# Four row buffers in place of two for folding the weights of a gated attention block's projections

## The chip, the cores and the metric

The kernel runs on one core of a Trainium2 chip. The metric is the device time of one execution in microseconds; of several executions the median is taken.

## The reference, cut to what matters

The block computes a cross attention with a gate and then a routed bias layer with a gate, for 32 sequences of 128 tokens and a model width of 1024:

```python
def proj(x, W, bias):
    y = x @ W.T + bias
    y = y.reshape(b, s, H, dk, M)                   # H = 16, dk = 16, M = 4
    return jnp.transpose(y, (0, 2, 1, 3, 4))
def interfere(x):
    return x + 0.1 * amp[0] * jnp.einsum('bhsdi,hij->bhsdj', x, interference)
qh, kh, vh = interfere(proj(q, Wq, bq)), interfere(proj(k, Wk, bk)), interfere(proj(v, Wv, bv))
scores = jnp.einsum('bhqdm,bhkdm->bhqkm', qh, kh) / math.sqrt(dk)
out = jnp.einsum('bhqkm,bhkdm->bhqdm', jax.nn.softmax(scores, axis=3), vh)
...
x = x + jnp.tanh(g_xattn[0]) * xattn(_layernorm(x), ctx, ctx, ...)
x = x + jnp.tanh(g_ffn[0]) * ffn(_layernorm(x), ...)
```

Here q is the normalised x, and k and v are the context. `interfere` mixes the four columns of each group of four in the projection's output. As it is linear, it can be multiplied into the weights once, before any token is projected; this is called folding here.

## The kernel before

The program is a row of stages, each a block of its own that all engines enter and leave together: the constants (among them `k.C`, eight 128x128 mixing matrices), the projection of the context to k and v (`projection_stage` with the tag `kv`), the projection of x to q (the same function, tag `q`), the output weights, and the attention with everything after it. The projections write their results to DRAM scratch, and the attention stage reads them from there.

A projection stage has three parts. First the **folding**: the weights come in rows of 128x1024 (512 KB), eight rows for each matrix, so `WT` is 16 rows in the kv stage (Wk, then Wv) and 8 in the q stage. Each row makes two blocks. For a block, PE multiplies four 128x128 pieces of the row with `k.C` into one of two PSUM banks `pT` (line 405; the trace has two records for each of these f32 matmuls, so 16 for a row), ACT copies the bank into the upper part of the weights `w_hi` (line 263), and DVE subtracts that from the bank to get the rest, `w_lo` (line 318). Then the biases are mixed (lines 411 and 414, copied out in lines 321 and 324), and then the loop over groups of tokens follows: load, transpose (line 432), three passes of matmuls (lines 445 and 455), results out.

What sets the order in the folding are semaphores written by hand. SP issues every DMA of the stage, in this order: the biases, the weight rows (line 203), the first activation tiles (line 214), and then loads and stores of the loop. A weight row goes to one of two of the activation tiles, `x[n % 2]`, and from the third row on SP waits for the count `folded`:

```python
for n in range(WT):
    if n >= 2:
        sp.wait_ge(folded, 2 * (n - 1))
    r = n % KC
    sp.dma_start(x[n % 2][:, :], ws[n // KC][r * P:(r + 1) * P, :]).then_inc(rows_in[n % 2], 16)
sp.wait_ge(folded, 2 * WT)
```

`folded` is raised by PE at the end of each block, so row n is issued when row n-2 has been multiplied. PE waits for `rows_in` ahead of a row and, from the third block on, for `fold_lo` of the block two before, which DVE raises when it has read the bank (lines 400 to 402). ACT waits for `folded` and DVE for `fold_hi` (lines 262 and 317).

The kv stage takes groups of two token tiles (`XR` is 2), so it has two tiles `x`, and two tiles `st_n` of the same size in which its v results are gathered (line 373) for the store in line 227. The q stage takes groups of four and has four tiles `x`; before PE's first transpose there, DVE and POOL normalise the tile (`norm`, lines 327 to 341).

Of the kernel before, what the change touches and what calls it, by code (L numbers as in the profile page):

```python
# [17 lines left out]
ACT = mybir.ActivationFunctionType  # L18
AX = mybir.AxisListType

P = 128
# [4 lines left out]
KC = D // P  # L26
# [99 lines left out]
def projection_stage(nc, k, tag, src, group, normalise, scale, w_t, b_t, out_hi, out_lo, w_n=None, b_n=None, out_n=None):  # L126
# [5 lines left out]
    ws = [w_t] + ([w_n] if w_n is not None else [])  # L132
    nw = len(ws)
    natural = w_n is not None
    halves = D // BANK
    CH = BANK // P
    outs = KC + (tiles * halves if natural else 0)
    OB = 4
    XR = tiles
    assert outs % OB == 0 and XR >= 2  # L140

    next_tile = {KC - 1 - tiles + t: t for t in range(tiles)}

    with ExitStack() as ctx:
# [3 lines left out]
        def ps(name, shape):  # L148
            return ctx.enter_context(nc.psum_tensor(f"{tag}_{name}", shape, F32))

        def sem(name):
            return nc.alloc_semaphore(f"{tag}_{name}")

        w_parts = [[sb(f"w{n}_{part}", [P, KC, D], F32R) for part in ("hi", "lo")] for n in range(nw)]
        actT = [[sb(f"actT{s}_{part}", [P, KC, group], F32R) for part in ("hi", "lo")] for s in range(2)]
        x = [sb(f"x{n}", [P, D]) for n in range(XR)]
# [7 lines left out]
        if natural:  # L164
            st_n = [sb(f"st_n{n}", [P, D]) for n in range(tiles)]
# [4 lines left out]
            rstd = sb("rstd", [P, 2, 2])  # L170
        pT = [ps(f"pT{n}", [P, CH, P]) for n in range(2)]
        pO = [ps(f"pO{n}", [P, BANK]) for n in range(OB)]

        rows_in = [sem(f"rows_in{n}") for n in range(2)]
        bias_in = sem("bias_in")
        folded = sem("folded")
        fold_hi, fold_lo = sem("fold_hi"), sem("fold_lo")
# [16 lines left out]
        @block.sync  # L194
        def _(sp):
            for n, bias in enumerate([b_t] + ([b_n] if natural else [])):
                sp.dma_start(bias_cols[:, n, :], bias.rearrange("(c p) -> p c", p=P),
                             allow_slow_non_contiguous=True).then_inc(bias_in, 16)
            for n in range(WT):
                if n >= 2:  # L200
                    sp.wait_ge(folded, 2 * (n - 1))
                r = n % KC
                sp.dma_start(x[n % 2][:, :], ws[n // KC][r * P:(r + 1) * P, :]).then_inc(rows_in[n % 2], 16)
            sp.wait_ge(folded, 2 * WT)

            def load(g, first):
                for t in range(tiles):
                    if not first:

                        if normalise:  # L210
                            sp.wait_ge(xn_done, (g - 1) * tiles + t + 1)
                        else:
                            sp.wait_ge(transposed, ((g - 1) * tiles + t + 1) * halves)
                    sp.dma_start(x[t][:, :], src[bass.ds((g * tiles + t) * P, P), :]).then_inc(x_in[t], 16)

            def step(g, last):
                if not last:
                    load(g + 1, False)
                for h in range(halves):
                    sp.wait_ge(res_out, g * outs + CH * (h + 1))  # L220
                    for st, out in ((st_hi[h], out_hi), (st_lo[h], out_lo)):
                        sp.dma_start(out[bass.ds(g * tiles, tiles), :, h * BANK:(h + 1) * BANK].rearrange("b p n -> p b n"),
                                     st[:, :, :, :].rearrange("p b c t -> p b (c t)")).then_inc(stored[h], 16)
                if natural:
                    for t in range(tiles):
                        sp.wait_ge(res_out, g * outs + KC + halves * (t + 1))
                        sp.dma_start(out_n[bass.ds((g * tiles + t) * P, P), :], st_n[t][:, :]).then_inc(stored_n[t], 16)

            load(0, True)
            step(0, False)  # L230
            step(1, False)
            with sp.Fori(1, groups // 2 - 1) as i:
                step(i * 2, False)
                step(i * 2 + 1, False)
            step(groups - 2, False)
            step(groups - 1, True)
            for h in range(halves):
                sp.wait_ge(stored[h], 32 * groups)
            if natural:
                for t in range(tiles):  # L240
                    sp.wait_ge(stored_n[t], 16 * groups)
# [15 lines left out]
        @block.scalar  # L257
        def _(act):

            for q in range(2 * WT):  # L260
                n, h = q // 2, q % 2
                act.wait_ge(folded, q + 1)
                nc.scalar.activation(w_parts[n // KC][0][:, CH * h:CH * (h + 1), (n % KC) * P:(n % KC + 1) * P],
                                     pT[q % 2][:, :, :], ACT.Copy).then_inc(fold_hi, 1)

            def act_hi(g, s, t, first):

                if not first and t == 0:
                    act.wait_ge(result, (g - 1) * outs)
                for h in range(halves):  # L270
                    act.wait_ge(transposed, (g * tiles + t) * halves + h + 1)
                    nc.scalar.activation(actT[s][0][:, CH * h:CH * (h + 1), t * P:(t + 1) * P], pT[h][:, :, :],
                                         ACT.Copy).then_inc(t_hi, 1)

            def result_hi(g, c):

                h = c // CH
                if c % CH == 0:
                    wait(act, stored[h], g * 32)
                act.wait_ge(result, g * outs + c + 1)  # L280
                nc.scalar.activation(st_hi[h][:, :, c % CH, :].bitcast(F32R),  # L281
                                     pO[c % OB][:, 0:group].rearrange("p (b t) -> p b t", t=P),
                                     ACT.Identity, bias=bias_t[:, c:c + 1]).then_inc(res_hi, 1)

            def step(g, s, early, last):
                for c in range(KC):
                    result_hi(g, c)
                    if not last and c in next_tile:
                        act_hi(g + 1, 1 - s, next_tile[c], early)

            act.wait_ge(bias_done, 1)
            for t in range(tiles):
                act_hi(0, 0, t, True)
            step(0, 0, True, False)
            step(1, 1, False, False)
            with act.Fori(1, groups // 2 - 1) as i:
                step(i * 2, 0, False, False)
                step(i * 2 + 1, 1, False, False)
            step(groups - 2, 0, False, False)
            step(groups - 1, 1, False, True)  # L300

        @block.vector
        def _(dve):
# [10 lines left out]
            for q in range(2 * WT):  # L314
                n, h = q // 2, q % 2
                at = (slice(None), slice(CH * h, CH * (h + 1)), slice((n % KC) * P, (n % KC + 1) * P))
                dve.wait_ge(fold_hi, q + 1)
                nc.vector.tensor_tensor(w_parts[n // KC][1][at], pT[q % 2][:, :, :],
                                        w_parts[n // KC][0][at].bitcast(F32), ALU.subtract).then_inc(fold_lo, 1)
            dve.wait_ge(bias_sum, 1)  # L320
            nc.vector.tensor_copy(bias_t[:, :], pO[0][:, 0:KC]).then_inc(bias_done, 1)
# [29 lines left out]
            def result_lo(g, c):  # L351
# [3 lines left out]
                nc.vector.scalar_tensor_tensor(out=st_lo[h][:, :, c % CH, :].bitcast(F32R),  # L355
                                               in0=pO[c % OB][:, 0:group].rearrange("p (b t) -> p b t", t=P),
                                               scalar=bias_t[:, c:c + 1], in1=st_hi[h][:, :, c % CH, :],
# [35 lines left out]
        def _(pe):  # L393
# [3 lines left out]
            for q in range(2 * WT):  # L397
                n, h = q // 2, q % 2
                if h == 0:
                    pe.wait_ge(rows_in[n % 2], 16 * (n // 2 + 1))  # L400
                if q >= 2:
                    pe.wait_ge(fold_lo, q - 1)
                for c in range(CH):
                    kc = CH * h + c
                    last = nc.tensor.matmul(pT[q % 2][:, c, :], x[n % 2][:, kc * P:(kc + 1) * P], k.C[:, n % KC, :],
                                            start=True, stop=True)
                last.then_inc(folded, 1)

            pe.wait_ge(bias_mixed, nw * KC)
            for c in range(KC):  # L410
                last = nc.tensor.matmul(pO[0][:, c:c + 1], bias_mix[0][:, c, :], k.ones[:, 0:1], start=True, stop=True)
            if natural:
                for h in range(halves):
                    last = nc.tensor.matmul(pO[1 + h][:, :], k.ones[:, :],
                                            bias_mix[1][:, CH * h:CH * (h + 1), :].rearrange("p c n -> p (c n)"),
                                            start=True, stop=True)
# [18 lines left out]
            def bank_free(g, j):  # L435
                if not (isinstance(g, int) and g * outs + j < OB):
                    pe.wait_ge(res_out, g * outs + j - OB + 1)
# [882 lines left out]
```

## Time and profile before

| | us |
|---|---|
| median of 3 executions | 2461.99 |
| lowest, highest | 2459.24, 2462.37 |
| the profiled execution's own time | 2455.57 |
| its span, first to last instruction | 2453.8 |
| PE matmul busy | 2311.5 |
| PE weight loads busy | 1990.0 |
| DVE busy | 1140.0 |
| ACT busy | 729.6 |
| POOL busy | 170.3 |

The profile is of one execution. Busy time is the union of an engine's instructions. In a timeline each row is an instruction, or several like it that follow each other, and in brackets stands how long its engine had been idle and which instruction or DMA released it. "SPq" is SP's queue of DMA issues; the length of such a row reaches from the first to the last issue of the row and holds SP's waits between them. The granted clock is a share of 2.4 GHz: 1.00 is 2.4 GHz and 0.50 is 1.2 GHz.

### The profile page before, as it was taken

The page shows a single profiled execution, that of the slowest core. Times are in us where ns is not written, and L with a number is a line of the kernel's source. Part 1 is how long each engine was busy: PE and PEld are TensorE (multiplying, and loading weights), DVE is VectorE, ACT ScalarE, POOL GpSimd, SP SyncE. Part 2 cuts the span into 40 slices and gives each one's busy share as a digit, 9 for nine tenths or more (in the row PEclk, how much of TensorE's full clock was granted, in tenths as well). Part 3 has the DMA queues.
Part 4 walks back from the last instruction along what each step waited for, and adds up shares of the span by engine and source line. Part 5 has one row for each costly group of instructions (what it writes and reads, how often), then busy time and mean ns, then how long its engine had stood idle before and what let it go on. Part 6 is the DMA issues. An engine that isn't in the chain of part 4 may idle for free. (4 is left out here: it accounts for less than half of the span.)

```text
span 2453.8 us, 49389 instructions
## 1 busy us (share of the span) xinstructions
PE 2311.5 (94%) x17708; PEld 1990.0 (81%) x17708; DVE 1140.0 (46%) x2462; ACT 729.6 (30%) x1476; POOL 170.3 (7%) x272
## 2 busy tenths in 40 slices
PE   5999999999999699999957999999999999999997
PEld 4899899899899578888846888888888888888885
DVE  4212112112111343443335566766666666666674
ACT  3111011011011121121122444444444444444442
POOL 0000000000000000000001111011101111111101
PEclk9999999999999889999976999999999999999998
DMA  4222222222222414333245445444444444444441
GB/s 136 87 104 86 77 106 91 77 94 94 85 94 76 139 60 171 123 118 140 100 159 130 133 136 145 142 128 144 134 145 128 145 132 147 127 145 133 145 115 53
DMA packets 196803, 289.93 MB, mean 118 GB/s; under 512 B 32560, under 2 KB 134960, under 8 KB 196720
## 3 DMA queue, kind: packets, MB, share of 16 engines
q1 hardware_dynamic: 192096, 286.39, 37.0%
q10 hardware_dynamic: 4624, 2.40, 0.4%
q8 instruction: 56, 0.92, 0.2%
q14 instruction: 27, 0.22, 0.0%
HBM read 185.92 MB, written 100.66 MB: 117 GB/s over the span
## 5 line engine op out<-in xcount | busy, mean ns | idle before, releaser
L1118 DVE TENSOR_REDUCE at_nmax<-at_pS 128x4 f32<-128x512 f32 x512 | 351.0, 686 | 215.6 <-PE at_pS L824 214.6
L980 ACT ACTIVATE at_probT<-at_pT 128x512 f32<-128x512 f32 x512 | 305.6, 597 | 332.1 <-PE at_pT L848 320.9
L848 PE MATMUL at_pT<-at_qp,at_kbd 100*128 100x128 f32 x2048 | 303.7, 271 | 1.7 <-DMA at_qp<-at_mT_lo 1.5
L848 PEld LDWEIGHTS at_pT<-at_qp,at_kbd 100*128 100x128 f32 x2048 | 277.6, 195 | 3.2 <-DMA at_qp<-at_mT_lo 2.4
L824 PE MATMUL at_pS<-at_kbd,at_qp 96*128 96x256 f32 x1024 | 242.1, 319 | 16.6 <-DMA at_kbd<-k_lo 14.3
L281 ACT ACTIVATE kv_st_hi<-kv_pO,kv_bias_t 128x256 fp32r<-128x256 f32 x128 | 60.9, 476 | 630.4 <-PE kv_pO L445 630.4
L824 PEld LDWEIGHTS at_pS<-at_kbd,at_qp 96*128 96x128 f32 x1024 | 171.5, 199 | 36.8 <-DMA at_kbd<-k_lo 15.4
L355 DVE SCALAR_TENSOR_TENSOR kv_st_lo<-kv_pO,kv_bias_t,kv_st_hi 128x256 fp32r<-128x256 f32 x128 | 62.1, 485 | 297.2 <-ACT kv_st_hi L281 297.2
L373 DVE TENSOR_TENSOR kv_st_n<-kv_pO,kv_bias_n 128x512 f32<-128x512 f32 x64 | 44.3, 692 | 299.5 <-PE kv_pO L455 299.5
L896 PE MATMUL at_pY<-wo_hi,at_att_hi 128*128 128x512 f32 x512 | 148.1, 411 | 5.3 <-DVE at_att_lo L1141 3.5
L445 PE MATMUL kv_pO<-kv_actT_hi,kv_w_hi 128*128 128x256 f32 x1024 | 146.0, 285 | 1.5 <-DVE kv_actT_lo L348 1.5
L896 PE MATMUL at_pY<-wo_hi,at_att_lo 128*128 128x512 f32 x512 | 146.6, 408 | 0.0
L896 PE MATMUL at_pY<-wo_lo,at_att_hi 128*128 128x512 f32 x512 | 146.3, 407 | 0.0
L445 PE MATMUL kv_pO<-kv_actT_hi,kv_w_lo 128*128 128x256 f32 x1024 | 143.7, 283 | 0.0
L445 PE MATMUL kv_pO<-kv_actT_lo,kv_w_hi 128*128 128x256 f32 x1024 | 143.6, 283 | 0.0
L863 PEld LDWEIGHTS at_pO<-at_probT,at_va 128*17 128x17 f32 x4096 | 102.0, 98 | 46.3 <-ACT at_probT L980 29.9
L863 PE MATMUL at_pO<-at_probT,at_va 128*17 128x128 f32 x4096 | 139.2, 277 | 0.0
L281 ACT ACTIVATE q_st_hi<-q_pO,q_bias_t 128x512 fp32r<-128x512 f32 x64 | 44.1, 689 | 306.2 <-PE q_pO L445 306.2
L445 PEld LDWEIGHTS kv_pO<-kv_actT_hi,kv_w_hi 128*128 128x128 f32 x1024 | 132.5, 191 | 2.9 <-DVE kv_actT_lo L348 1.7
L1002 ACT ACTIVATE at_outT<-at_pO 128x512 f32<-128x512 f32 x128 | 76.5, 598 | 192.4 <-PE at_pO L863 192.4
L355 DVE SCALAR_TENSOR_TENSOR q_st_lo<-q_pO,q_bias_t,q_st_hi 128x512 fp32r<-128x512 f32 x64 | 48.0, 750 | 181.6 <-ACT q_st_hi L281 181.6
L445 PE MATMUL q_pO<-q_actT_hi,q_w_hi 128*128 128x512 f32 x512 | 131.0, 398 | 1.4 <-DVE q_actT_lo L348 1.4
(135 smaller groups left out, 3687.5 us busy)
## 6 DMA issues: line engine op xcount, KB each, us to landing
at_qp<-q_hi SPq DMA_DIRECT2D x256, 128.0 KB, 2.8
at_kbd<-k_hi SPq DMA_DIRECT2D x512, 64.0 KB, 2.8
kv_x<-in_ctx_dram SPq DMA_DIRECT2D x32, 512.0 KB, 4.2
k_hi<-kv_st_hi SPq DMA_DIRECT2D x32, 512.0 KB, 2.8
k_lo<-kv_st_lo SPq DMA_DIRECT2D x32, 512.0 KB, 3.7
v_rows<-kv_st_n SPq DMA_DIRECT2D x32, 512.0 KB, 2.7
q_x<-in_x_dram SPq DMA_DIRECT2D x32, 512.0 KB, 8.1
q_hi<-q_st_hi SPq DMA_DIRECT2D x16, 1024.0 KB, 4.3
```

Of the source, the lines that this page charges most:

```text
L281: nc.scalar.activation(st_hi[h][:, :, c % CH, :].bitcast(F32R), pO[c % OB][:, 0:group].rearrange("p (b t) -> p b t", t=P), ACT.Identity, b ...
L355: nc.vector.scalar_tensor_tensor(out=st_lo[h][:, :, c % CH, :].bitcast(F32R), in0=pO[c % OB][:, 0:group].rearrange("p (b t) -> p b t", t=P ...
L373: nc.vector.tensor_tensor(st_n[t][:, h * BANK:(h + 1) * BANK], pO[j % OB][:, :], bias_n[:, h * BANK:(h + 1) * BANK], ALU.add).then_inc(res ...
L445: last = nc.tensor.matmul(pO[c % OB][:, 0:group], w_parts[0][a][:, kc, c * P:(c + 1) * P], actT[s][b][:, kc, :], start=(n == 0 and kc == 0 ...
L824: last = nc.tensor.matmul(pS[u % 2][:, 2 * j:2 * j + 2, :], qp[n][0:SR, q, c, :], kbd[n][0:SR, :, q, c, :], start=True, stop=True)
L848: last = nc.tensor.matmul(pT[u % 2][:, h, :], kbd[n][:, a, q, c, :], qp[n][:, q, c, :], start=True, stop=True)
L863: last = nc.tensor.matmul(pO[h * VW:h * VW + VC, g, :], va[s][:, u * UH + h, :], probT[u % RING][:, h, :], start=True, stop=True)
L896: last = nc.tensor.matmul(pY[:, :], att[s][a][:, kc, :], k.wo_parts[c][:, kc, h * BANK:(h + 1) * BANK], start=(n == 0), stop=(n == TERMS - 1))
L980: nc.scalar.activation(probT[u % RING][:, :, :], pT[u % 2][:, :, :], ACT.Exp).then_inc(exped, 1)
L1002: nc.scalar.activation(outT[n % 2][:, :, :], pO[:, :, :], ACT.Copy).then_inc(out_copied, 1)
L1118: nc.vector.tensor_reduce(by_head[:, half * 2:half * 2 + 2, :, c], pS[u % 2][:, :, :].rearrange("p (j a) k -> p j a k", a=2), AX.X, ALU.ma ...
```

## The change

The weight rows go through four buffers. In the kv stage these are the two tiles `x` and the two tiles `st_n`, in the q stage the four tiles `x`; there are four semaphores `rows_in`, and a row's load waits for the row four before. The PSUM banks of the folding get a name of their own, `pF`, which stands for the same two banks `pT`, and `FB` is 2.

```diff
+    RW = 4
...
-        rows_in = [sem(f"rows_in{n}") for n in range(2)]
+        pF = pT
+        FB = len(pF)
+
+        w_rows = (x + st_n if natural else x)[0:RW]
+        rows_in = [sem(f"rows_in{n}") for n in range(RW)]
...
             for n in range(WT):
-                if n >= 2:
-                    sp.wait_ge(folded, 2 * (n - 1))
+                if n >= RW:
+                    sp.wait_ge(folded, 2 * (n - RW + 1))
                 r = n % KC
-                sp.dma_start(x[n % 2][:, :], ws[n // KC][r * P:(r + 1) * P, :]).then_inc(rows_in[n % 2], 16)
+                sp.dma_start(w_rows[n % RW][:, :], ws[n // KC][r * P:(r + 1) * P, :]).then_inc(rows_in[n % RW], 16)
...
-                    pe.wait_ge(rows_in[n % 2], 16 * (n // 2 + 1))
-                if q >= 2:
-                    pe.wait_ge(fold_lo, q - 1)
+                    pe.wait_ge(rows_in[n % RW], 16 * (n // RW + 1))
+                if q >= FB:
+                    pe.wait_ge(fold_lo, q - FB + 1)
                 for c in range(CH):
                     kc = CH * h + c
-                    last = nc.tensor.matmul(pT[q % 2][:, c, :], x[n % 2][:, kc * P:(kc + 1) * P], k.C[:, n % KC, :],
+                    last = nc.tensor.matmul(pF[q % FB][:, c, :], w_rows[n % RW][:, kc * P:(kc + 1) * P], k.C[:, n % KC, :],
                                             start=True, stop=True)
```

On ACT and DVE only the name of the bank changes (lines 264 and 318). No instruction changes its place on an engine. On SP, in the kv stage, the queue of issues from the biases to the loop's first loads stood like this before (`x6` are six issues in a row, and "waits" names the semaphore):

```order
L197 DMA kv_bias_cols<-in_L_xattn_bk_dram 128x8x1
L197 DMA kv_bias_cols<-in_L_xattn_bv_dram 128x8x1
L203 DMA kv_x<-in_L_xattn_Wk_dram 128x1024 x2
L203 DMA kv_x<-in_L_xattn_Wk_dram 128x1024 [waits kv_folded] x6
L203 DMA kv_x<-in_L_xattn_Wv_dram 128x1024 [waits kv_folded] x8
L214 DMA kv_x<-in_ctx_dram 128x1024 [waits kv_folded]
L214 DMA kv_x<-in_ctx_dram 128x1024
```

The same piece of the queue after the change, in which the loads of weight rows have line 207 and those of activations line 218:

```order
L201 DMA kv_bias_cols<-in_L_xattn_bk_dram 128x8x1
L201 DMA kv_bias_cols<-in_L_xattn_bv_dram 128x8x1
L207 DMA kv_x<-in_L_xattn_Wk_dram 128x1024 x2
L207 DMA kv_st_n<-in_L_xattn_Wk_dram 128x1024 x2
L207 DMA kv_x<-in_L_xattn_Wk_dram 128x1024 [waits kv_folded] x2
L207 DMA kv_st_n<-in_L_xattn_Wk_dram 128x1024 [waits kv_folded] x2
L207 DMA kv_x<-in_L_xattn_Wv_dram 128x1024 [waits kv_folded] x2
L207 DMA kv_st_n<-in_L_xattn_Wv_dram 128x1024 [waits kv_folded] x2
L207 DMA kv_x<-in_L_xattn_Wv_dram 128x1024 [waits kv_folded] x2
L207 DMA kv_st_n<-in_L_xattn_Wv_dram 128x1024 [waits kv_folded] x2
L218 DMA kv_x<-in_ctx_dram 128x1024 [waits kv_folded]
L218 DMA kv_x<-in_ctx_dram 128x1024
```

Four loads in place of two now stand ahead of the first wait; the order of the sixteen rows and of what follows them is the same.

## Rows read from the trace of the kernel before

**Rows 1.** The page: span, and busy time of each engine.

```profile
span 2453.8 us, 49389 instructions
...
PE 2311.5 (94%) x17708; PEld 1990.0 (81%) x17708; DVE 1140.0 (46%) x2462; ACT 729.6 (30%) x1476; POOL 170.3 (7%) x272
```

**Rows 2.** Timeline of 0 to 70 us: start, length, engine, instruction, [idle before <-releaser].

```profile
14.00 22.10 SPq L203 DMA_DIRECT2D kv_x<-in_L_xattn_Wk_dram  x8
...
18.04 6.35 PE L405 MATMUL kv_pT<-C,kv_x 128*128 128x128 f32 x32 [18.04 <-DMA kv_x<-in_L_xattn_Wk_dram]
...
24.03 0.69 DVE L318 TENSOR_TENSOR kv_w_lo<-kv_pT,kv_w_hi 128x512 fp32r<-128x512 f32 x1 [0.85 <-ACT kv_w_hi L263]
...
25.06 0.69 DVE L318 TENSOR_TENSOR kv_w_lo<-kv_pT,kv_w_hi 128x512 fp32r<-128x512 f32 x1 [0.33 <-ACT kv_w_hi L263]
...
25.38 2.05 PE L405 MATMUL kv_pT<-C,kv_x 128*128 128x128 f32 x16 [0.98 <-DMA kv_x<-in_L_xattn_Wk_dram]
26.57 0.60 ACT L263 ACTIVATE kv_w_hi<-kv_pT 128x512 fp32r<-128x512 f32 x1 [1.54 <-PE kv_pT L405]
27.20 0.69 DVE L318 TENSOR_TENSOR kv_w_lo<-kv_pT,kv_w_hi 128x512 fp32r<-128x512 f32 x1 [1.45 <-ACT kv_w_hi L263]
...
28.04 2.02 PE L405 MATMUL kv_pT<-C,kv_x 128*128 128x128 f32 x16 [0.61 <-DVE kv_w_lo L318]
...
29.20 0.60 ACT L263 ACTIVATE kv_w_hi<-kv_pT 128x512 fp32r<-128x512 f32 x1 [1.14 <-PE kv_pT L405]
...
62.40 2.05 PE L405 MATMUL kv_pT<-C,kv_x 128*128 128x128 f32 x16 [0.92 <-DMA kv_x<-in_L_xattn_Wv_dram]
...
64.48 5.02 SPq L214 DMA_DIRECT2D kv_x<-in_ctx_dram  x3
...
68.04 1.10 PE L432 MATMUL kv_pT<-ident,kv_x 128*128 128x128 f32 x8
```

**Rows 3.** Waits of PE, 12 to 64 us: total us, times, longest.

```profile
PE kv_pT L405 <- DMA kv_x<-in_L_xattn_Wk_dram: 22.3, 6, 18.0
PE kv_pT L405 <- DMA kv_x<-in_L_xattn_Wv_dram: 6.6, 8, 1.1
```

**Rows 4.** Timeline of 800 to 875 us, all engines.

```profile
820.51 22.09 SPq L203 DMA_DIRECT2D q_x<-in_L_xattn_Wq_dram  x8
...
824.50 4.88 PE L405 MATMUL q_pT<-C,q_x 128*128 128x128 f32 x24 [8.31 <-DMA q_x<-in_L_xattn_Wq_dram]
...
830.04 0.69 DVE L318 TENSOR_TENSOR q_w_lo<-q_pT,q_w_hi 128x512 fp32r<-128x512 f32 x1 [0.43 <-ACT q_w_hi L263]
...
831.49 0.69 DVE L318 TENSOR_TENSOR q_w_lo<-q_pT,q_w_hi 128x512 fp32r<-128x512 f32 x1 [0.76 <-ACT q_w_hi L263]
...
831.84 2.05 PE L405 MATMUL q_pT<-C,q_x 128*128 128x128 f32 x16 [1.01 <-DMA q_x<-in_L_xattn_Wq_dram]
...
845.93 2.05 PE L405 MATMUL q_pT<-C,q_x 128*128 128x128 f32 x16 [0.75 <-DMA q_x<-in_L_xattn_Wq_dram]
...
848.01 18.82 SPq L214 DMA_DIRECT2D q_x<-in_x_dram  x8
...
851.57 1.29 DVE L332 BATCH_NORM_STATS2 q_stats<-q_x 128x6 f32<-128x512 f32 x2 [1.70 <-DMA q_x<-in_x_dram]
```

**Rows 5.** Windows: stretch, length, busy us per engine, granted clock, DMA share, GB/s.

```profile
31.00:42.00 11.00, 8.18 (x64) 7.44 (x64) 5.26 (x8) 4.64 (x8) 0.00 (x0) 1.00 0.66 193
852.00:854.00 2.00, 0.00 (x0) 0.00 (x0) 1.26 (x5) 0.00 (x0) 0.55 (x1) 0.59 0.97 361
```

**Rows 6.** The page's DMA issues: count, KB each, median us to landing.

```profile
kv_x<-in_ctx_dram SPq DMA_DIRECT2D x32, 512.0 KB, 4.2
...
q_x<-in_x_dram SPq DMA_DIRECT2D x32, 512.0 KB, 8.1
```

**Rows 7.** Windows of line 824 alone (score matmuls), columns as in rows 5.

```profile
1311.00:1336.00 25.00, 8.43 (x22) 5.88 (x22) 0.50 0.45 119
1340.00:1365.00 25.00, 6.25 (x27) 3.99 (x26) 1.00 0.54 150
```

More of the change, by code:

```diff
@@ L263, in _ @@
                 nc.scalar.activation(w_parts[n // KC][0][:, CH * h:CH * (h + 1), (n % KC) * P:(n % KC + 1) * P],
-                                     pT[q % 2][:, :, :], ACT.Copy).then_inc(fold_hi, 1)
+                                     pF[q % FB][:, :, :], ACT.Copy).then_inc(fold_hi, 1)
             def act_hi(g, s, t, first):
@@ L317, in _ @@
                 dve.wait_ge(fold_hi, q + 1)
-                nc.vector.tensor_tensor(w_parts[n // KC][1][at], pT[q % 2][:, :, :],
+                nc.vector.tensor_tensor(w_parts[n // KC][1][at], pF[q % FB][:, :, :],
                                         w_parts[n // KC][0][at].bitcast(F32), ALU.subtract).then_inc(fold_lo, 1)
```

## The prediction

> **What bounds the kernel now.** I read the page first: the span is 2453.8 us, the matmul engine is busy 94% of it [rows 1], so at most 6% can be gained from waits. The two folding phases are among the few places where PE waits. In the timeline of the first projection stage the reader is to see the sixteen weight rows go by on PE: two rows from 18.04, then one row (16 matmul records, two blocks) of 2.05 us at each start from 25.38 to 62.40 [rows 2]. That is 37.02 us for 13 periods, 2.85 us a row, so 0.80 us a row is idle. The table of waits says who ended it: nearly always the DMA of a weight row (8 times, 6.6 us, for Wv alone; the 22.3 us of Wk hold the 18.0 us before the first row) [rows 3]. The cause stands in the code: a row's buffer is one of two, its next load waits for both blocks of the row, and the load then takes 3.5 us (64.48 to 68.04 is one like it [rows 2]), against some 2.6 us of work on the other row.
>
> But a second chain runs just under the DMA. A block's PSUM bank is filled by PE, read by ACT (0.60 us), read by DVE (0.69 us), and only then filled again. At 28.04 PE was released by that chain and not by a transfer: DVE started 27.20, ended 27.89, PE went on 0.15 us later; ACT's first blocks of the two rows start at 26.57 and 29.20, 2.63 us apart [rows 2]. With two banks, which the change keeps, a row can't take less than 2.63 us.
>
> **The change, part by part.**
>
> *Four buffers.* Row n's load now waits for row n-4. From its issue to its use lie then about three rows, 7.9 us, against 3.5 us of landing; rows 2 and 3 are issued with the first two and wait for nothing. So the waits for DMA after the first row go, and the bank chain is what is late next. In the first stage the first bank would let row 2 start at 24.03 + 0.69 + 0.15 = 24.87 in place of 25.38, and the second bank is what holds it from there: DVE starts on the second block of row 1 at 25.06, ends 25.75, so PE can fill it at 25.90. Thirteen rows later that is 25.90 + 13 x 2.63 = 60.09, and the block (half of 2.05) ends at 61.11. Before, the last row ended at 62.40 + 2.05 = 64.45. **Gain 3.34 us.**
>
> In the q stage there are eight rows. DVE starts on row 1's second block at 831.49 [rows 4], ends 832.18, PE fills it at 832.33; five rows later 845.48, end 846.50. Before: 845.93 + 2.05 = 847.98. **Gain 1.48 us.** The first block of row 2 could start as soon as 831.0 (830.04 + 0.69 + 0.15 = 830.88) in place of 831.84, but this lead of 0.96 us doesn't survive: PE takes its blocks in order, and the second bank is later.
>
> *What hangs on the end of the folding.* SP issues the first activation tiles 0.03 us after the last row (64.48, 848.01), and the first use is 3.56 us later in both stages (68.04, 851.57) [rows 2, 4]. The bias matmuls lie inside that time. So the whole gain passes on to the stage's own loop, and from there, as the stages follow each other over barriers, to the end.
>
> *The head.* The first row can't come earlier, it is the same first load. Does it come later, now that three loads stand behind it and not one? Nearest rows: at 64.48 two tiles of 512 KB are loaded first, at 848.01 four, and the first is used after 3.56 us both times [rows 2, 4]. So I take 0. The other end is given under the rivals.
>
> *Edits at nothing.* In the first stage rows 2 and 3 go to the v staging tiles; these are first written by DVE after the first group's results, long after PE has read the last row. SP loses two waits a stage and gains no instruction; the loads stand in the same order in the same queue, with nothing else in it between the bias loads and the activation tiles. The names pF and FB stand for the same two banks. No engine gets an instruction more. Should the cover fail (a row landing later than 7.9 us), PE would wait for DMA again as now: no loss against before. The rate needed, 512 KB in 2.63 us, is 199 GB/s; 193 were moved at a share of 0.66 in this phase, 361 at 0.97 in another [rows 5].
>
> *Sum.* 3.34 + 1.48 = 4.82 us. The profiled execution took 2455.57 us (span and 1.8 us around it), 6.4 us less than the median of the runs, 2461.99; the phases don't depend on that, so I take the sum from the median: 2461.99 - 4.8 = **2457.2 us**, -0.196%. What a measurement of this kernel can tell from no change is about 0.2%, 4.9 us: the forecast stands on the bound itself.
>
> **Rivals.**
>
> *A. A deeper queue lengthens each landing.* A load's time grows here with what else is under way: the x tiles of the q stage land after 8.1 us at the median, those of ctx after 4.2 [rows 6], where the same tile with quiet queues took 3.56. If the first row is later by d in both stages, the gain is 4.8 - 2d, for the later rows have slack. From the rows d lies between 0 (the four tiles at 848.01) and 4.6 (8.1 - 3.5, a queue shared with stores). The middle of the low half, 1.2 us, gives 2.4 us of gain, 2459.6 us. Against it: 848.01 is the same pattern and shows none. The Trainium skill (DMA: Bandwidth & Descriptors, Latency and other measured facts) states that the HBM access time rises from 0.2 us on average to 2 us at high load and is the main part of a transfer's fixed cost. An estimate by that page would be d = 1.8 us, a gain of 1.2 us, 2460.8 us; the trace so far disagrees, 3.56 us with one and with three loads behind.
>
> *B. Slower: the four first loads share the engines evenly.* Then the first row lands with the fourth, three transfers later. At 361 GB/s one is 1.45 us, at 193 / 0.66 = 292 GB/s 1.80 us [rows 5], so d = 4.4 to 5.4 us, and the time changes by 2d - 4.8 = +4.0 to +6.0 us: 2466 to 2468 us. It decides from d = 2.4 us on. For it: all of them run on the same engines. Against it: again the four tiles of 848.01, the first of which was used while the others were still landing (361 GB/s until after 852 [rows 5]).
>
> *C. The granted clock falls elsewhere.* In the attention stage PE runs at half clock (0.50, 1.2 GHz) in 1311 to 1336, and at 1.00 (2.4 GHz) in 1340 to 1365 [rows 7]. Everything there now comes 5 us sooner, and the rise may come sooner or later against the work. Price: in 25 us at half clock 22 score matmuls were run, at full clock 27, so 0.19 us for each us of delay; the end of a PE bound wholly by its clock would be 0.5. Ten us either way are 2 to 5 us: a gain of up to 9.8 us, 2452.2, or none, 2462. That the four executions shown spread from 2455.57 to 2462.37 speaks for such a thing, and that it is as likely in the kernel before.
>
> *D. The change does nothing* if the waits were not the DMA's. The table of waits speaks against it [rows 3]; 2462. I give it nothing of its own.
>
> **How the numbers follow.** Forecast 0.72: 4.8 us, spread by the runs (2459.24 to 2462.37 before, so some 2 us in a difference) over both sides of the bound: 0.42 faster, 0.29 within, 0.01 slower. I lean to faster since the transfers' waits before vary (0.8 us at the mean of Wv's eight, 1.1 at the longest [rows 3]) and can only add to the old time. A 0.09: 0.08 within, 0.01 faster. B 0.04: 0.02 within, 0.02 slower. C 0.15: 0.08 faster, 0.05 within, 0.02 slower. Together faster 0.51, within 0.44, slower 0.05. Range: the low end is C's 2452, the high end is A with a slow set of runs, 2462.5; it leaves out B and the far ends of C.
>
> **What would show it.** Right: the rows of the first folding stand 2.63 us apart, all released by DVE; the last ends near 61.1; the q folding takes 1.5 us less from its first matmul; the first row starts again about 4.0 us after its issue; the loops and the attention stage keep their lengths. Wrong in the chain: periods other than 2.63. Wrong in the head (A, B): a first row that starts over 1 us later after its issue. C: another length of the stretch at half clock, with the folding as forecast. The forecast is wrong if the two foldings together are not 4 to 5.5 us shorter.

## The result, and the profile after

Timed in turn with the kernel before, 18 runs each, the change took 2455.52 us at the median (2448.52 to 2460.91) against 2460.97 us (2453.01 to 2465.68). The ratio is 0.9976 with a 95% interval of 0.9967 to 0.9986: faster by 0.24%, some 6 us, with an interval of 3.4 to 8.1 us.

The profiled execution took 2457.89 us, with a span of 2456.1 us. That is 2.3 us *longer* than the profiled span of before, though the change made the kernel faster. The rows show why both are so. First the folding of the kv stage, the timeline of PE after the change (row columns as in [rows 2]; the folding matmuls are at line 409 now, the bias matmuls at 415):

```profile
18.20 6.36 PE L409 MATMUL kv_pT<-C,kv_x 128*128 128x128 f32 x32 [18.20 <-DMA kv_x<-in_L_xattn_Wk_dram]
24.85 2.28 PE L409 MATMUL kv_pT<-C,kv_st_n 128*128 128x128 f32 x16 [0.29 <-DVE kv_w_lo L322]
27.48 2.22 PE L409 MATMUL kv_pT<-C,kv_st_n 128*128 128x128 f32 x16 [0.35 <-DVE kv_w_lo L322]
...
35.38 2.03 PE L409 MATMUL kv_pT<-C,kv_st_n 128*128 128x128 f32 x16 [0.54 <-DVE kv_w_lo L322]
38.02 2.02 PE L409 MATMUL kv_pT<-C,kv_st_n 128*128 128x128 f32 x16 [0.60 <-DVE kv_w_lo L322]
...
59.09 2.02 PE L409 MATMUL kv_pT<-C,kv_st_n 128*128 128x128 f32 x16 [0.61 <-DVE kv_w_lo L322]
60.95 1.84 PE L415 MATMUL kv_pO<-ones,kv_st_hi 128*128 128x1 f32 x16
```

The first row is released by its DMA, and each row from the third on by `kv_w_lo`, that is, by DVE's reading of the bank. The rows stand 2.63 us apart (24.85, 27.48, ..., 59.09 is 13 steps of 2.634). From the first folding matmul to the first bias matmul it is 60.95 - 18.20 = 42.75 us; before it was 46.25 (18.04 to 64.29). The folding is 3.50 us shorter, though it begins 0.16 us later.

SP's queue in the same stretch:

```profile
14.18 1.04 SPq L207 DMA_DIRECT2D kv_x<-in_L_xattn_Wk_dram  x2
15.26 0.91 SPq L207 DMA_DIRECT2D kv_st_n<-in_L_xattn_Wk_dram  x2
...
61.14 7.36 SPq L218 DMA_DIRECT2D kv_x<-in_ctx_dram  x4
```

Four loads go out between 14.18 and 16.17 without a wait. The first row is used 4.02 us after its issue, as before (14.00 to 18.04 in [rows 2], 4.04 us): the two loads more behind it cost it nothing. After the last row the activation tiles are issued 3.34 us sooner than in [rows 2].

The waits of PE from 12 to 61 us, to be held against [rows 3]:

```profile
PE kv_pT L409 <- DMA kv_x<-in_L_xattn_Wk_dram: 18.2, 1, 18.2
PE kv_pT L409 <- DVE kv_w_lo L322: 7.6, 14, 0.6
```

One wait for a transfer is left, the first. Of the 14 later ones each is now for DVE, 0.6 us at the longest. The loads did not get faster; two of the four groups of weight loads, 12 to 60 us (count, KB each, median us to landing):

```profile
kv_st_n<-in_L_xattn_Wk_dram SPq DMA_DIRECT2D x4, 512.0 KB, 4.6
...
kv_x<-in_L_xattn_Wv_dram SPq DMA_DIRECT2D x4, 512.0 KB, 3.6
```

The medians before were 3.5 (Wk) and 3.6 (Wv). A landing now takes as long or longer, but PE no longer waits for it.

The q stage, all engines, against [rows 4]:

```profile
821.14 4.74 PE L409 MATMUL q_pT<-C,q_x 128*128 128x128 f32 x24 [8.34 <-DMA q_x<-in_L_xattn_Wq_dram]
...
826.30 2.21 PE L409 MATMUL q_pT<-C,q_x 128*128 128x128 f32 x16 [0.42 <-DVE q_w_lo L322]
...
828.87 2.27 PE L409 MATMUL q_pT<-C,q_x 128*128 128x128 f32 x16 [0.36 <-DVE q_w_lo L322]
...
840.55 2.34 PE L409 MATMUL q_pT<-C,q_x 128*128 128x128 f32 x16 [0.23 <-DVE q_w_lo L322]
...
842.73 1.84 PE L415 MATMUL q_pO<-ones,q_st_hi 128*128 128x1 f32 x16
842.92 18.99 SPq L218 DMA_DIRECT2D q_x<-in_x_dram  x8
...
846.64 1.29 DVE L336 BATCH_NORM_STATS2 q_stats<-q_x 128x6 f32<-128x512 f32 x2 [1.86 <-DMA q_x<-in_x_dram]
```

From the first folding matmul to the first bias matmul it is 842.73 - 821.14 = 21.59 us, 23.32 before (824.50 to 847.82): 1.73 us shorter. The activation tiles follow after 0.19 us and are first used 3.72 us after their issue, 0.16 us later than before. The loops between and behind the foldings have kept their length: 60.95 to the issue of the q biases at 816.69 is 755.74 us, 755.78 before; and the last eight matmuls of the q projection start 397.07 us behind the bias matmuls (1239.80), 396.98 before (1244.80). So at the end of the projections the kernel is 5.0 us ahead. What follows, the attention stage above all, then takes 7.3 us longer in this execution. Its granted clock goes with most of that. Windows of the profiled execution before (stretch, length, busy us of PE, PEld, DVE, ACT, POOL, granted clock, DMA share, GB/s):

```profile
1332.00:1335.00 3.00, 3.00 (x28) 2.77 (x30) 1.72 (x3) 1.49 (x4) 0.00 (x0) 0.50 0.20 59
1335.00:1338.00 3.00, 2.60 (x32) 1.96 (x23) 0.88 (x2) 1.32 (x3) 0.00 (x0) 0.66 0.72 191
```

and after the change:

```profile
1347.00:1350.00 3.00, 3.00 (x23) 2.04 (x26) 0.45 (x1) 0.60 (x1) 0.00 (x0) 0.50 0.64 155
1350.00:1353.00 3.00, 3.00 (x40) 2.45 (x29) 0.87 (x2) 1.37 (x3) 0.00 (x0) 0.92 0.57 146
```

The clock falls to 0.50 (1.2 GHz) when PE idles behind the q projection, near 1251.7 before and 1245 after, and rises to 1.00 (2.4 GHz) near 1337 before, but only near 1350.5 after: half clock of some 85 us and 105 us. PE is as busy in the one as in the other before it rises (3.00 of 3.00 us). The length at half clock varies from run to run, in both kernels alike. Over the 18 runs of the changed kernel, half clock in a whole run (twice the missing share of the mean granted clock, times the span) lies between 122 and 162 us, and the time follows it by 0.30 us for each us, with a correlation of 0.97 and 1.0 us of scatter left. The 23 runs of the kernel before that were timed with the first experiments give 0.31 (correlation 0.90), the 23 timed with the last ones 0.25 (0.91). By these prices the 20 us more in this profile are worth 5 to 6 us, most of the 7.3.

### The profile page after: what moved, and what is told of

It is laid out like the page before. It is cut to its first block and busy times, and to the rows that moved or that the text cites. A ratio compares the mean times of both kernels' runs of the same rounds, so it can differ in the third digit from the quotient of the medians.

```text
span 2456.1 us, 49389 instructions
## 1 busy us (share of the span) xinstructions
PE 2321.4 (95%) x17708; PEld 1997.6 (81%) x17708; DVE 1139.9 (46%) x2462; ACT 730.0 (30%) x1476; POOL 170.0 (7%) x272
```

## The experiments

Below, "at equal half clock" means: each run's time moved by 0.30 us for each us that its half clock differs from 140 us, then the mean. Within one set this takes away much of the spread; it is a correction by correlation and not a measurement. The first four experiments share 23 runs of the kernel before, at 2459.38 us (median), 2457.7 us at equal half clock. The last four share 23 others, at 2463.39 us, 2460.0 us at equal half clock.

**Four banks.** On the changed kernel, two more PSUM banks for the folding:

```diff
-        pF = pT
+        pF = pT + [ps(f"pF{n}", [P, CH, P]) for n in range(2)]
```

> Four row buffers and four PSUM banks for the folding (two new banks beside pT). My theory, that after the change the two banks alone set the row's period (2.63 us): with four banks PE itself sets it, 2.02 to 2.05 us a row, no wait for DVE's w_lo in the folding, the kv folding about 13 x 0.6 = 7.5 us shorter than after the change and the q folding about 5 x 0.6 = 3 us, together 10 us less than the changed kernel at an equal length of half clock. Rival, that the DMA is bound close below 2.63: rows stay at 2.3 to 2.6 us with PE waiting for the weight rows again. The time itself also carries the length of half clock in the attention stage, about 0.3 us for each us of it over the 18 runs of the changed kernel.

Measured: 2438.33 us (2430.2 to 2440.71), ratio to before 0.9902 (0.9884 to 0.9921). PE's timeline of the kv folding:

```profile
18.23 3.50 PE L409 MATMUL kv_pT<-C,kv_x 128*128 128x128 f32 x16 [18.23 <-DMA kv_x<-in_L_xattn_Wk_dram]
21.56 1.95 PE L409 MATMUL kv_pF<-C,kv_x 128*128 128x128 f32 x16
23.35 1.95 PE L409 MATMUL kv_pT<-C,kv_st_n 128*128 128x128 f32 x16
25.14 1.95 PE L409 MATMUL kv_pF<-C,kv_st_n 128*128 128x128 f32 x16
...
46.58 1.95 PE L409 MATMUL kv_pF<-C,kv_st_n 128*128 128x128 f32 x16
48.36 1.84 PE L415 MATMUL kv_pO<-ones,kv_st_hi 128*128 128x1 f32 x16
```

The theory holds as to what bounds the changed kernel: with two more banks every wait in the kv folding behind the first row's is gone. Its number was wrong. The rows start 1.787 us apart (23.35 to 46.58 is 13 rows), not 2.02 to 2.05. The 2.05 us of a row in [rows 2] had been read as PE's own time, but it is from the start of the first matmul to the end of the last, and in rows that follow each other that tail overlaps the next row: even here a row spans 1.95 us. The kv folding takes 48.36 - 18.23 = 30.13 us, the q folding 825.08 - 808.46 = 16.62, together 17.6 us less than after the change; at equal half clock the time is 2436.2, 21.5 us below the kernel before.

**Two rows, four banks.** The same, with two row buffers as before the change:

```diff
-    RW = 4
+    RW = 2
```

> Two row buffers as before the change, but four PSUM banks. My theory: a row's buffer takes 2.05 us of PE and 3.55 us of issue and landing, 5.6 us for two rows, 2.8 us a row as before; no gain over the kernel before (within 1 us in the foldings), all waits in the folding on DMA. Rival, that the banks were the bound before and not the transfers: the foldings shorten by 3 us or more.

Measured: 2461.81 us (2457.57 to 2468.05), ratio 1.0011 (0.9997 to 1.0025); at equal half clock 2457.7 us, as before. The kv folding takes 45.76 us and the q folding 23.15, 0.5 and 0.2 less than before. The waits of PE from 12 to 60 us:

```profile
PE kv_pT L409 <- DMA kv_x<-in_L_xattn_Wk_dram: 21.7, 4, 18.2
PE kv_pT L409 <- DMA kv_x<-in_L_xattn_Wv_dram: 3.8, 4, 1.0
PE kv_pF L409 <- DMA kv_x<-in_L_xattn_Wk_dram: 2.0, 3, 0.8
PE kv_pF L409 <- DMA kv_x<-in_L_xattn_Wv_dram: 1.7, 3, 0.6
```

Every wait is for a transfer. The banks alone buy less than 1 us in the foldings while two buffers hold the rows; the same two banks behind four buffers bought 17.6 us there.

**Three rows.** The changed kernel with three buffers, `RW = 3`, and two banks:

> Three row buffers, two banks. My theory: 5.6 us of one buffer's cycle over three rows is 1.9 us, below the 2.63 us of the banks, so the foldings are as long as with four buffers (within 0.3 us) and PE waits for DVE alone. Rival, that the gain comes with the number of buffers (each one hides more of the landing): about half of the gain, rows between 2.63 and 2.85 us, some waits for DMA.

Measured: 2453.51 us (2450.5 to 2458.89), ratio 0.9976 (0.9963 to 0.9989), at equal half clock 2453.3 us, 4.4 below the kernel before in the same set. The waits of PE, 12 to 60 us:

```profile
PE kv_pT L409 <- DMA kv_x<-in_L_xattn_Wk_dram: 18.2, 1, 18.2
PE kv_pT L409 <- DVE kv_w_lo L322: 7.1, 15, 0.6
```

The kv folding takes 42.63 us and the q folding 21.49, those of four buffers within 0.15 us. The gain doesn't grow with the number of buffers: it is had as soon as the transfer is no longer the later of the two.

**Early activation tiles.** As the first experiment, and the first tiles are loaded as their buffers come free:

```diff
-            sp.wait_ge(folded, 2 * WT)
...
-                    if not first:
+                    if first:
+                        sp.wait_ge(folded, 2 * (WT - RW + t + 1))
+                    else:
```

> As e1, and the first activation tile t is loaded when the last weight row in its buffer has been multiplied, not after the last row of all. My theory: in the q stage DVE's first statistics start right after its bias copy and no longer wait for the tile, 1.8 us sooner; in the kv stage nothing, as PE's bias matmuls take as long as the landing (0.1 us). So 1.8 us less than e1. Rival, that the tiles' loads then delay the last weight rows: rows over 2.05 us at the end of the folding and no gain.

Measured: 2437.58 us (2433.81 to 2442.62), ratio 0.9903 (0.9888 to 0.9918): not to be told from the first experiment by its time (2435.2 against 2436.2 at equal half clock, with scatters of 1.6 and 1.9 us in six runs each). The traces tell more. PE in the q stage without the edit:

```profile
808.46 3.75 PE L409 MATMUL q_pT<-C,q_x 128*128 128x128 f32 x16 [8.24 <-DMA q_x<-in_L_xattn_Wq_dram]
...
825.08 1.84 PE L415 MATMUL q_pO<-ones,q_st_hi 128*128 128x1 f32 x16
832.15 1.97 PE L436 MATMUL q_pT<-ident,q_xn 128*128 128x128 f32 x8 [5.23 <-DVE q_xn L344]
...
851.15 2.01 PE L449 MATMUL q_pO<-q_actT_lo,q_w_hi 128*128 128x512 f32 x8
...
871.14 1.03 PE L436 MATMUL q_pT<-ident,q_xn 128*128 128x128 f32 x8
```

and with it:

```profile
825.11 1.84 PE L414 MATMUL q_pO<-ones,q_st_hi 128*128 128x1 f32 x16
830.32 1.97 PE L435 MATMUL q_pT<-ident,q_xn 128*128 128x128 f32 x8 [3.37 <-DVE q_xn L343]
...
849.64 2.52 PE L448 MATMUL q_pO<-q_actT_lo,q_w_hi 128*128 128x512 f32 x8
...
870.15 1.04 PE L435 MATMUL q_pT<-ident,q_xn 128*128 128x128 f32 x8
```

From the bias matmuls to the first transposes (line 436, 435 with the edit) it was 7.07 us and is 5.21: the 1.8 us expected are there (1.86), and no row of the folding is longer. But the transposes after the first block of results start 46.06 us behind the bias matmuls without it and 45.04 with it, so only 1.0 is left. PE had come 1.8 us sooner to its dense matmuls while the clock was still at half, and the first eight after the first pass spanned 2.01 us (at 851.15) without the edit and 2.52 (at 849.64) with it. The granted clock is 0.50 over 846 to 849 and 0.71 over 849 to 852 in both executions. So here the rise didn't move with the work, and a part of the gain ahead of it was given back.

**Three banks, and three rows with four banks.** One run each, to find how little is enough. First `pF = pT + [ps("pF0", [P, CH, P])]`, with four rows:

> Four row buffers and three banks. Theory: the chain of a bank, 2.63 us, over three blocks is 0.88 us, just below PE's own 0.89 us a block (1.787 us a row with four banks), so the foldings take as long as with four banks, within 0.5 us: kv about 30.1 us from the first folding matmul to the first bias matmul, q about 16.6. Rival, that the chain grows when PE, ACT and DVE overlap closer: rows of 1.9 to 2.1 us, PE waiting for w_lo.

Measured: kv folding 49.91 - 18.27 = 31.64 us, q folding 826.38 - 810.35 = 16.03; 2443.54 us in its single run. The waits of PE, 12 to 53 us:

```profile
PE kv_pT L409 <- DMA kv_x<-in_L_xattn_Wk_dram: 18.3, 1, 18.3
PE kv_pF L409 <- DMA kv_st_n<-in_L_xattn_Wv_dram: 0.9, 1, 0.9
```

No wait for DVE at all: three banks are enough, as the theory had it, even on the narrow margin of 0.88 to 0.89 us. Its time for the kv stage missed: the folding is 1.5 us longer than with four banks, where 0.5 had been allowed. About 1.2 us of that lie at one transfer that came 0.9 us late, which the theory had not, and 0.3 us in the first two rows. (The q folding is 0.6 us shorter than with four banks as the clock rose sooner against the work: 1.00 from 814 on, from a first matmul at 810.35; with four banks it averages 0.63 over 811 to 814, from a first matmul at 808.46.) A row is now taken every 1.79 us, and the landings have grown. That shows plainly with three rows and four banks:

> Three row buffers and four banks. Theory: a buffer's cycle is 1.8 us of PE and 3.55 us from issue to landing, 5.35 us for three rows, 1.78 us a row, on the edge of PE's 1.787: rows of 1.8 to 1.9 us with some short waits for DMA, kv folding 30 to 32 us. Rival, that a landing takes longer at the higher rate (512 KB in 1.8 us is 293 GB/s): rows over 2 us.

Measured: kv folding 56.21 - 18.31 = 37.90 us, q folding 18.43; 2450.1 us in its single run. The DMA issues of 12 to 50 us (count, KB each, median us to landing):

```profile
kv_x<-in_L_xattn_Wk_dram SPq DMA_DIRECT2D x6, 512.0 KB, 4.6
kv_x<-in_L_xattn_Wv_dram SPq DMA_DIRECT2D x5, 512.0 KB, 4.6
kv_st_n<-in_L_xattn_Wv_dram SPq DMA_DIRECT2D x3, 512.0 KB, 4.8
kv_st_n<-in_L_xattn_Wk_dram SPq DMA_DIRECT2D x2, 512.0 KB, 5.2
```

Here the theory fell and the rival holds. It took 3.55 us for a landing, from the kernel before; at the higher rate a landing takes 4.6 to 5.2, and a buffer's cycle over three rows becomes (1.8 + 4.6) / 3 = 2.1 us and more. From the third row on the rows take 2.32 us each at the mean (23.69 to 56.21 is 14 rows).

**Work for PE ahead of the attention stage.** On the changed kernel, matmuls whose result nothing uses, to hold the granted clock up:

```diff
+            def keep_busy(times):
+                for _ in range(times):
+                    nc.tensor.matmul(pY[:, :], k.wo_parts[0][:, 0, 0:P], k.wo_parts[0][:, 0, 0:BANK], start=True, stop=True)
+
+            keep_busy(16)
             rounds(pe, step)
```

> The changed kernel with 16 more matmuls on PE at the start of the attention stage (128x128 by 128x512, result unused), where PE idles some 12 us before its first score matmul. Theory, that the spread of the runs is the length of half clock at the start of the attention stage: these raise the clock to 1.00 within some 6 us, it stays up for the stage's start in a part or all of the runs, half clock falls from 120 to 160 us a run to 80 to 110, and the time falls by 0.3 us for each us of it, some 10 us, to about 2445. Rival, that the thin stretch that follows (PE idle for half of the time up to 1305) lowers the clock again: no gain, 2455, same spread. If the matmuls don't raise the clock they cost up to 1 us.

Measured: 2457.14 us (2449.01 to 2460.64), ratio 0.9976 (0.9965 to 0.9987), the same ratio as the change without them. Half clock in the 12 runs is 117 to 157 us, not the 80 to 110 of the theory. Windows of the profiled execution:

```profile
1284.00:1288.00 4.00, 2.57 (x6) 2.12 (x7) 2.15 (x3) 0.00 (x0) 2.61 (x2) 0.50 0.01 2
1288.00:1292.00 4.00, 3.34 (x11) 2.29 (x10) 4.00 (x5) 0.00 (x0) 4.00 (x3) 0.79 0.65 181
1292.00:1296.00 4.00, 0.73 (x4) 0.53 (x4) 4.00 (x4) 0.00 (x0) 1.65 (x6) 1.00 0.94 250
1296.00:1300.00 4.00, 1.98 (x6) 1.58 (x7) 3.00 (x5) 0.00 (x0) 1.70 (x4) 0.57 1.13 204
1300.00:1304.00 4.00, 3.04 (x10) 1.98 (x9) 2.84 (x5) 0.27 (x1) 0.00 (x0) 0.50 0.53 88
...
1348.00:1352.00 4.00, 4.00 (x43) 2.69 (x42) 0.57 (x1) 0.92 (x3) 0.00 (x0) 0.61 0.51 142
1352.00:1356.00 4.00, 4.00 (x28) 3.53 (x27) 1.98 (x7) 1.69 (x4) 0.00 (x0) 1.00 0.69 190
```

The 16 matmuls start at 1285.4 and do raise the clock, and the thin stretch behind them lowers it by 1300, to rise again near 1350. The rival holds as to the time and the clock. The second form adds three of them behind each of the first eight units:

```diff
+                if isinstance(i, int) and i == 0 and u < T_LAG:
+                    keep_busy(3)
```

> As e6, and three such matmuls more behind the scores of each of the first eight units, so that PE is busy through the filling of the pipeline as well. Theory: the clock stays up, half clock 80 to 95 us in each run, spread of the runs under 5 us, time near 2443 even with 24 x 0.4 = 9.6 us of added matmuls, most of which fall into PE's idle time. Rival, that the added matmuls lie in the path: slower than e6 by some us though the clock is up.

Measured: 2457.38 us (2453.63 to 2460.51), ratio 0.9977 (0.9964 to 0.9990). In its profiled execution the clock is at 1.00 from 1300 to 1308 and at 0.50 again from 1308 to about 1352. No gain either: half clock in its 11 runs is 128 to 152 us in place of 80 to 95, and the theory that a few dense matmuls carry the clock over the start of the stage fell. At equal half clock it is some 2 us slower than the first form (2457.5 against 2455.1), so a part of the added matmuls seems to lie in the path, as the rival had it.

## Why the prediction was right, point by point

The forecast was 4.8 us off the median; measured were about 6, with the forecast inside the interval, and at equal half clock 4.4 with three buffers, whose foldings are as long. The likeliest case came in, close to the bound on which it had been put. The medians alone are weak support: single runs of either kernel scatter over some 12 us, and the interval would take in anything from 3.4 to 8.1. What bears the prediction out is the chain in the foldings, 5.23 us. Three of its steps were off all the same: how long the second bank holds, the price of the clock, and the attention stage, which was to keep its length and did not in the profiled execution.

- **The transfers' waits go, the bank chain stays, at 2.63 us a row.** As the rows show: 14 waits, all for DVE, steps of 2.634 us. Later rows did land later in part, 4.6 us in place of 3.5, well inside the 7.9 us given. That two buffers were the bound is shown by the two-row experiment, and that the banks are next by the one with four.
- **kv 3.34 us, q 1.48 us.** Measured 3.50 and 1.73, 5.23 in place of 4.82. The step that was a little off is that the second bank holds row 2's lead for good. In the kv stage the rows' spans shrink from 2.28 us (24.85) over 2.03 (35.38) to 2.02: the second block closes up on the first by some 0.06 us a row and is level after five rows. In the q stage the rows of PE that stand above begin with a row's second block up to 834.01, and their steps are 2.57 us (826.30 to 828.87), not 2.63: the same closing up. So 2.63 us a row is what the two banks come to once the second has closed up, and not the least that a bank can take, as the prediction had it. That the last row of the kv stage ends at 59.09 + 2.02 = 61.11, to the hundredth as forecast, is luck: the folding began 0.16 us later and was 0.16 us shorter than forecast.
- **The first row is not later.** 4.02 us from issue to use against 4.04. Rival B, the even sharing, is out, and so is rival A as to the first row. The rule of the Trainium skill that was weighed there (DMA: Bandwidth & Descriptors, Latency and other measured facts), that the access time of HBM rises with load, finds no sign in the first load of four. For loads that run closely behind others the trace agrees with its direction: with three rows and four banks landings take 4.6 to 5.2 us in place of 3.5. Whether that is a longer access, or loads that share the DMA engines, these rows don't tell apart.
- **The whole gain passes on.** It reached the end of the projections, 5.0 of 5.23 us, through loops of nearly unchanged length; 0.16 us of the difference is the later start ahead of the first folding.
- **Rival C, the clock.** It was there in size, in each run, but not as a consequence of the change: half clock varies over 40 us in the runs of either kernel, and its mean is 144.5 us both in the 18 runs of the changed kernel and in the first 23 of the kernel before. Its price was taken as 0.19 us for each us from the score matmuls and is 0.25 to 0.31 by the runs. It hid the gain in the one execution that was profiled. What sets the moment of the rise stays open: in the profiles of the kernel before, the changed one and the two with added matmuls it comes for good between 1337 and 1352 us, with PE all but fully busy for over 20 us ahead of it, and the two attempts to bring it on had lost it again by 1308.

## What to carry to other kernels

Where a wait ends on a transfer, look for the second chain just under it: the row released by DVE at 28.04 set the size of this gain, and removing it as well, with two more banks, made 6 us into 21. Take an engine's own period from rows that follow each other without a wait, not from the length of a row that stands alone, which holds the pipeline's tail. Before a gain of 0.2% is read from two profiles, compare the granted clock of the stretches that the change didn't touch.

## What was not expected of the hardware

With banks and buffers to spare a row of the folding takes 1.787 us of PE, 112 ns for each of the 16 records, though each record is listed with some 275 ns: the listed lengths overlap and can't be added up. And in the attention stage after the change the granted clock stayed at 0.50 from 1305 to 1350 while PE was busy for 43.9 of the 45 us; in the folding of the q stage, with a first matmul at 821.14, it was 0.50 up to 824 and 0.86 over 824 to 827.
